# A second buffer for the kept values, neighbour products one tile further ahead, and a split row norm

**Profiler page.** The page is one execution under the profiler, slowest core; times in us unless marked ns, Lnnn a source line. Parts: engine busy times, 40 slices in busy tenths (PEclk is TensorE's granted clock), DMA queues, the critical chain, the costliest instruction groups (busy, mean ns, idle before and its releaser), DMA issues.

```text
span 2858.2 us, 41212 instructions
## 1 busy us (share of the span) xinstructions
PE 2701.9 (95%) x11968; PEld 1997.0 (70%) x11968; DVE 2185.6 (76%) x5101; ACT 1735.7 (61%) x3180; POOL 116.6 (4%) x170
## 2 busy tenths in 40 slices
PE   6699999999998499999999999999998999999997
PEld 4477777777785266666666666666666888888886
DVE  4678778778775888888988898889982477666773
ACT  4878878888874777777777777778743311111110
POOL 0000000000000001010011101010101000000000
PEclk9899999999998799999999999999999999999999
DMA  1121111111111011111011111111101022222220
GB/s 66 41 74 51 62 64 50 62 63 50 62 61 64 14 38 42 47 34 53 28 54 32 49 32 49 39 42 39 40 28 65 24 79 91 87 77 77 77 79 29
DMA packets 40599, 151.10 MB, mean 53 GB/s; under 512 B 5937, under 2 KB 19696, under 8 KB 40048
## 3 DMA queue, kind: packets, MB, share of 16 engines
q1 hardware_dynamic: 40432, 149.53, 15.2%
HBM read 142.70 MB, written 3.41 MB: 51 GB/s over the span
## 4 chain that ended last, share of the span: by engine, by line
PE 35%; DVE 35%; DVEq 15%; issue 10%; ACT 3%; DMA 1%; ACTq 1%; SPq 0%; POOL 0%; POOLq 0%
PE bank_l L664 10%; PE bank_t L659 10%; DVE cand L1032 6%; DVE a_buf L1023 6%; DVE tops L1267 5%; DVEq L979 5%; PE bank_s L530 5%; DVE a_buf L1099 4%; PE bank_xa L484 4%; DVEq L1234 2%; DVEq L1221 2%; DVE col_part L1242 1%; DVE ranked L1039 1%; DVEq L1244 1%; DVEq L1043 1%
## 5 line engine op out<-in xcount | busy, mean ns | idle before, releaser
L530 PE MATMUL bank_s<-fb,ring 128*128 128x512 f32 x1352 | 619.6, 594 | 0.0
L530 PEld LDWEIGHTS bank_s<-fb,ring 128*128 128x128 f32 x1352 | 252.4, 190 | 244.2 <-issue 234.7
L484 PE MATMUL bank_xa<-xs,tr 128*128 128x256 f32 x1352 | 325.6, 382 | 10.1 <-ACT tr L677 10.1
L530 PE MATMUL bank_s<-xs,ring 128*128 128x257 f32 x1352 | 330.0, 379 | 0.8 <-DMA ring<-in_adj_t 0.8
L484 PE MATMUL bank_xa<-xa,tr 128*128 128x256 f32 x1352 | 321.0, 379 | 0.0
L484 PEld LDWEIGHTS bank_xa<-xa,tr 128*128 128x128 f32 x1352 | 251.9, 189 | 86.3 <-issue 59.8
L659 PE MATMUL bank_t<-fb,e 128*128 128x258 f32 x1352 | 299.0, 380 | 1.3 <-ACT fb L677 1.3
L664 PE MATMUL bank_l<-xa,kq 128*128 128x257 f32 x1352 | 297.9, 379 | 2.1 <-DVE kq L1371 2.1
L914 ACT ACTIVATE a_buf<-a_buf 128x3328 f32<-128x3328 f32 x26 | 77.4, 2977 | 356.0 <-DVE a_buf L1364 356.0
L484 PEld LDWEIGHTS bank_xa<-xs,tr 128*128 128x128 f32 x1352 | 248.1, 189 | 59.4 <-ACT tr L677 28.5
L659 PEld LDWEIGHTS bank_t<-fb,e 128*128 128x128 f32 x1352 | 255.8, 189 | 40.2 <-issue 1.5
(11 more groups left out here) (217 smaller groups left out, 3910.4 us busy)
## 6 DMA issues: line engine op xcount, KB each, us to landing
ring<-in_adj_t SPq DMA_DIRECT2D x104, 832.0 KB, 4.6
e<-in_adj_t SPq DMA_DIRECT2D x52, 832.0 KB, 5.8
fb<-in_x SPq DMA_DIRECT2D x2, 1664.0 KB, 8.4
q_st<-kq SPq DMA_DIRECT2D x104, 32.0 KB, 3.1
kq<-in_x SPq DMA_DIRECT2D x26, 128.0 KB, 4.3
out<-stage SPq DMA_DIRECT2D x25, 128.0 KB, 1.7
kq<-in_u_all SPq DMA_DIRECT2D x1, 1536.0 KB, 6.6
ring<-in_rows SPq DMA_DIRECT2D x1, 384.0 KB, 3.6
```

Of the source, the lines that this page charges most:

```text
L484: last = mm(o, t[:, b * P:(b + 1) * P], other, start=start, stop=stop)
L530: last = mm(bank_s[:, 0:width], ring[:, half, b * P:(b + 1) * P], src[:, j * row:j * row + width], start=(j == 0), stop=(j == NT - 1))
```

**Timings so far.**

| | us |
|---|---|
| median of 3 runs | 2860.47 (2858.45 to 2863.25) |
| the profiled execution, its time | 2860.14 |
| the profiled execution, its span | 2858.2 |

**Task.**

```python
h = relu(layernorm(x))
n = N; S = adj + eye(n)
Rf = S / clip(S.sum(axis=1, keepdims=True), 1e-12)
Rb = S / clip(S.sum(axis=0), 1e-12)[:, None]
Xf = Xb = Xa = h; Z = 0
for s in range(2):
    logits = (Xa @ W1) @ W2 @ (Xa @ W3).T
    A = softmax(where(kept top-0.9 mass of the row, logits, -inf))
    Xf = Rf @ Xf; Xb = Rb @ Xb; Xa = A @ Xa
    Z = Z + Xf @ U1[s] + Xb @ U2[s] + Xa @ U3[s]
x = x + layernorm(h + Z) * gamma + beta
h = relu(layernorm(x))
# second layer, with adj_a = adj_b = adj
ta = adj @ h
attn_a, attn_b = sigmoid([ta, h] @ Wa.T + ba), sigmoid([ta, h] @ Wb.T + bb)
g = h @ W_sa
e = where(adj != 0, exp(-leaky_relu(s_left[:, None] + s_right[None, :])), 0)
x = x + sigmoid(attn_a * ((e / (e.sum(1) + 1e-5)) @ g) + attn_b * (adj @ (h @ W_gcnb) + b_gcnb))
```

**Modification.**

- `a_buf` becomes `a_bufs[2]`, taken by the tile's parity. The wait on the transposes moves to the head of VectorE's iteration and asks for those of tile k-2 (`a_free`). `junk`, which held results that nobody reads, goes; these are now written to the tile's `a_buf`. `drop_ties` (a rare branch) does without `junk`.
- `s_product` of tile 0 is issued ahead of the loop of tiles, and that of tile k+1 in iteration k. The loads of the adjacency, the copy out of `bank_s` and the column sums (`add_columns`) move one tile with it; step 1's scaled products get two buffers (`s_st`).
- The weights of the second layer are loaded ahead of the last three row loads, and prepared inside the last iteration (`late_weights`). The row norm is made for tiles 0 to 23 there, and for tiles 24 and 25 after two pairs of row tiles (`EARLY`) have been copied.
- VectorE waits for `xa_ready` of two tiles back before it releases a tile. `SCRATCH` falls from 1024 to 256.

The diff, cut; left out are only lines in which `a_buf` becomes `a_bufs[par]`, and `drop_ties`.

```diff
@@ -40,8 +40,9 @@
 FILL = ((1, 3, 4, 4, 4, 4, 2), (3, 3, 3, 3, 3, 3, 3, 2))
 SLACK = 4e-6
 WARM = 28
+EARLY = 2
 AHEAD = (1, 0)
-SCRATCH = 1024
+SCRATCH = 256
 
 
 FIRST = ((0.264, 2.558, -2.683), (0.143, 2.265, -2.499))
...
@@ -88,12 +89,13 @@
         xa = sb("xa", [P, NT * W])
         kq = [sb(f"kq{s}", [P, NP]) for s in range(2)]
         e_buf = [sb(f"e{i}", [P, NP]) for i in range(2)]
-        a_buf = sb("a_buf", [P, NP])
+        a_bufs = [sb(f"a_buf{i}", [P, NP]) for i in range(2)]
+        a_buf = a_bufs[0]
         ring = sb("ring", [P, 2, HALF * P])
         tr = [sb(f"tr{i}", [P, 4 * P]) for i in range(4)]
-        junk = sb("junk", [P, NP], U8)
         junk_act = sb("junk_act", [P, NP], I8)
         stage = sb("stage", [P, 6 * D])
+        s_st = [sb("s_st", [P, 2 * D]), stage[:, 2 * D:4 * D]]
 
         ident = sb("ident", [P, P])
         ones = sb("ones", [P, 1])
...
@@ -302,6 +304,18 @@
             iteration(NT - 1, 1, True, True, False)
             iteration(NT, 0, False, True, False)
 
+        def late_steps(eng, iteration, last_norm):
+
+            iteration(0, 0, True, False, True)
+            for first, end in ((0, EARLY), (EARLY, PAIRS - 1)):
+                with eng.Fori(first, end) as pr:
+                    iteration(2 * pr + 1, 1, True, True, True)
+                    iteration(2 * pr + 2, 0, True, True, True)
+                if first == 0:
+                    last_norm()
+            iteration(NT - 1, 1, True, True, False)
+            iteration(NT, 0, False, True, False)
+
 
         @block.sync
         def _(sp):
...
@@ -335,6 +349,8 @@
                     sp.dma_start(ring[:, half, :], adj_t[bass.ds(2 * k + half, 1), :, :].rearrange(
                         "a p n -> (a p) n")).then_inc(adj_in[half], 16)
 
+            load_adj(0, 0)
+
             def load_x_row(t):
 
                 sp.wait_ge(x1_ready, 1 + t)
...
@@ -350,13 +366,14 @@
                     sp.dma_start(u_sb, u_all).then_inc(u_in, 16)
                     sp.dma_start(gamma, rows[:, 0:D]).then_inc(ln_in, 16)
                     sp.dma_start(beta[0], rows[:, D:D + P]).then_inc(ln_in, 16)
+                    load_adj(1, 0)
 
                 def loads(k, par):
                     if real(k + 2):
                         sp.wait_ge(l_done, NL * (step * NT + k + 1))
                         load_q(step, k + 2, par)
-                    if real(k):
-                        load_adj(step, k)
+                    if real(k + 1):
+                        load_adj(step, k + 1)
                     if step == 1 and real(k - 3):
                         load_x_row(k - 3)
 
...
@@ -365,13 +382,15 @@
                 with sp.Fori(2, PAIRS - 1) as pr:
                     for u in range(2):
                         loads(2 * pr + u, u)
-                for k in range(NT - 2, NT if step == 0 else NT + 3):
+                for k in range(NT - 2, NT):
                     loads(k, k % 2)
             sp.wait_ge(adj_used, 4 * NT + 2)
             sp.dma_start(wh_sb, wh).then_inc(late_in, 16)
             sp.dma_start(wg_sb, wg).then_inc(late_in, 16)
             sp.dma_start(rows_sb, rows[:, 2 * D:5 * D]).then_inc(late_in, 16)
             sp.dma_start(gb_sb[:, :], gate_bias).then_inc(late_in, 16)
+            for k in range(NT, NT + 3):
+                load_x_row(k - 3)
 
             def load_full(k, par):
                 for half in range(2):
...
@@ -551,10 +570,11 @@
                                               j == 0, j == NT - 1) for j in range(4 * c, min(4 * c + 4, NT))])
 
                 def four_blocks(c):
-                    return [stage[:, (4 * c + b) * P:(4 * c + b + 1) * P] for b in range(4)]
+                    rows = (stage[:, 0:2 * D], s_st[par], stage[:, 4 * D:6 * D])[c]
+                    return [rows[:, b * P:(b + 1) * P] for b in range(4)]
 
                 def transpose_a(c):
-                    transpose_blocks(chunk_bank[c], [a_buf[:, j * P:(j + 1) * P]
+                    transpose_blocks(chunk_bank[c], [a_bufs[par][:, j * P:(j + 1) * P]
                                                      for j in range(4 * c, min(4 * c + 4, NT))])
 
                 pe.wait_ge(tr_ready, g + 2)
...
@@ -597,7 +617,7 @@
 
             for step in range(2):
                 def iteration(k, par):
-                    between = s_product(step, k) if real(k) else iter(())
+                    between = s_product(step, k + 1) if real(k + 1) else iter(())
 
                     def first_logits():
                         if real(k + 2):
...
@@ -622,6 +642,8 @@
                 logits(step, 1, 1, range(NL))
                 if step == 1:
                     pe.wait_ge(xb_ready, 1)
+                for _ in s_product(step, 0):
+                    pass
                 tiles(pe, iteration)
 
 
...
@@ -800,14 +822,14 @@
                     yield lambda: mass_below(par)
                 yield lambda: move_guess(step, moves - 1, par)
 
-            def out_of_s(step, k):
+            def out_of_s(step, k, par):
                 act.wait_ge(adj_used, 2 * (step * NT + k) + 4)
                 if step == 0:
                     copy(inv_sums[:, bass.ds(2 * k, 1)], bank_s[:, D:D + 1])
                     copy(fb[:, bass.ds(k * 2 * D + D, D)], bank_s[:, 0:D]).then_inc(s_ready, 1)
                 else:
-                    copy(stage[:, 2 * D:3 * D], bank_s[:, 0:D], inv_sums[:, bass.ds(2 * k, 1)])
-                    copy(stage[:, 3 * D:4 * D], bank_s[:, D:2 * D],
+                    copy(s_st[par][:, 0:D], bank_s[:, 0:D], inv_sums[:, bass.ds(2 * k, 1)])
+                    copy(s_st[par][:, D:2 * D], bank_s[:, D:2 * D],
                          inv_sums[:, bass.ds(2 * k + 1, 1)]).then_inc(s_ready, 1)
 
             def copy_last_chunk(step, k, par):
...
@@ -850,6 +872,14 @@
                 act.drain()
                 nc.scalar.activation(row, row, ACT.Identity, scale=root, bias=offset).then_inc(y_normed, 1)
 
+            def roots(count, rows):
+
+                act.wait_ge(stats_ready, count)
+                nc.scalar.activation(std[:, rows], std[:, rows], ACT.Ln)
+                act.drain()
+                nc.scalar.activation(rstd[:, rows], std[:, rows], ACT.Exp, scale=-0.5).then_inc(std_ready, 1)
+                act.wait_ge(rstd_ready, count)
+
             nc.scalar.preload_act_table_set("natural_log_exp_and_others")
             for step in range(2):
                 def iteration(k, par):
...
@@ -857,8 +887,8 @@
                     product = product_parts(step, k - 1, 1 - par) if real(k - 1) else iter(())
                     if real(k + 1) and not first(k):
                         copy_logits(step, k + 1, 1 - par, range(4))
-                    if real(k - 1):
-                        out_of_s(step, k - 1)
+                    if real(k) and not first(k):
+                        out_of_s(step, k, par)
                     if real(k - 2):
                         copy_last_chunk(step, k - 2, par)
                     if real(k + 1) and not first(k):
...
@@ -874,6 +904,9 @@
                             one()
                         if two:
                             two()
+                    if step == 1 and k is NT + 1:
+                        roots(2, slice(0, NT - 2))
+                        norm_relu(stage[:, 4 * D:5 * D], 0, x1_row(0)).then_inc(h_ready, 1)
                     if step == 1 and real(k - 2):
                         y_norm(k - 2)
 
...
@@ -883,14 +916,9 @@
                     part()
                 if step == 1:
                     act.wait_ge(xb_ready, 1)
+                out_of_s(step, 0, 0)
                 tiles(act, iteration)
 
-
-            act.wait_ge(stats_ready, 2)
-            nc.scalar.activation(std[:, :], std[:, :], ACT.Ln)
-            act.drain()
-            nc.scalar.activation(rstd[:, :], std[:, :], ACT.Exp, scale=-0.5).then_inc(std_ready, 1)
-            act.wait_ge(rstd_ready, 2)
 
             def h_product(k, par, begins, ends, ahead):
                 if ahead:
...
@@ -904,8 +932,7 @@
                     copy(hb[:, bass.ds(3 * (k - 1), 3)], of_hh[:, D:D + 3])
                     copy(slb[:, bass.ds((k - 1) * P, P)], of_sl[:, 0:P]).then_inc(hh_ready, 1)
 
-            norm_relu(stage[:, 4 * D:5 * D], 0, x1_row(0)).then_inc(h_ready, 1)
-            steps(act, h_product)
+            late_steps(act, h_product, lambda: roots(3, slice(NT - 2, NT)))
             act.drain().then_inc(sl_ready, 1)
 
 
...
@@ -937,9 +964,9 @@
             V.memset(signs[:, 1:2], 1.0)
             V.tensor_scalar(real_row[:, :], ident[:, P - 1:P], -1.0, 1.0, ALU.mult, ALU.add)
 
-            def copy_rows(first, h_first, keep_rows):
-
-                with dve.Fori(0, PAIRS) as pr:
+            def copy_rows(first, h_first, keep_rows, pairs=(0, PAIRS)):
+
+                with dve.Fori(*pairs) as pr:
                     for u in range(2):
                         k = 2 * pr + u
                         dve.wait_ge(h_ready, h_first + k + 1)
...
@@ -950,16 +977,16 @@
```

(110 more changed lines are left out.)

**Forecast.** TensorE was taken to bound step 0 and VectorE step 1, with tile periods unchanged. Gains of 11 + 9 + 9 = 29 us, and a little from fewer buffer waits, gave 2831 us, range 2819 to 2844.

**After the run.**

| | us |
|---|---|
| median before, four runs | 2859.82 (2858.45 to 2863.25) |
| median after, four runs | 2841.24 (2838.91 to 2842.84) |
| the profiled execution after, its time | 2839.66 |
| the profiled execution after, its span | 2837.8 |

A forecast was written before the change was run, and what follows sets the result against it.

The forecast's parts named there:

- the seam between the two steps: Start and end of step 0: a neighbour product fills TensorE's 22.3 us idle time, step 1 starts earlier; 11 us gained.
- the end of step 1: Last tile of step 1: VectorE releases tile 25 at about 2145, its transposes no longer waiting until 2154.1; 9 us gained.
- the row norm of the second layer: After step 1's last product: the first five row tiles no longer need tiles 24 and 25; 9 us gained.
- 23 us for VectorE's last tile: End of step 0: after tile 24 at 840, VectorE needs about 23 us for tile 25, releasing it at 863.5.
- its column sums were already made: End of step 0: tile 25 has its column sums already made, part of the claim of about 23 us on VectorE.
- The strongest alternative: Rival in the one-buffer run: the buffer's wait costs in every tile; 15 us or more slower; no chance given.
- VectorE, without its waits for the buffer, releases tile 25 at about 2145: End of step 1: release at about 2145, against transposes that waited until 2154.1 before; 9 us gained.
- About 10 us go: Behind step 1's last product: of TensorE's 11.1 us standing for weights and norm, about 10 us go.
- Less some 1 us: Row tiles of the second layer: joining the second part of the norm costs some 1 us.
- The way to the slower side: Both steps: reordered ScalarE queue makes TensorE wait 1.5 us more per tile, 78 us, about 2909 us; slower had chance 0.03.

**Why the prediction was right, and which of its terms were too large.**

The forecast was 2831 us, faster, in a range of 2819 to 2844; measured were 2841.2 us. The direction and the three places (the seam between the two steps, the end of step 1, the row norm of the second layer) were right. The sum was not: 29 us were forecast and 18.3 came (20.4 in the profiled executions, whose parts are used below). The measured time lies 2.8 us inside the slow end of the range: its width caught what two of the three terms had too much.

**The main cause** is at the end of step 0: the last tile is released by VectorE, and TensorE is free for it, early enough that step 1 starts 12.0 us sooner, of 20.4 in all. One neighbour product less lies in its last iteration, because one more is done in the idle time at the step's start, where TensorE's wait fell from 22.3 us to two waits of 5.4. VectorE, with a buffer of its own, releases the last tile at 862.3 instead of 869.0, in time for it: the last tile's transposes began 10.9 us earlier and step 1's first tile was released 12.0 us earlier. Forecast were 11, with 23 us for VectorE's last tile; it took 22.5. That its column sums were already made was no part of this: they still stand ahead of the tile, 3.7 us from 839.9 on, and the 22.5 us hold them. Neither the order nor the buffer does it alone. With one buffer put back VectorE waited 5.8 us for the transposes of tile 24, TensorE 5.2 us for VectorE, and the kernel was 12.6 us slower; with the old order put back VectorE released the tile at 863.4 but TensorE reached it at 873.9, behind a neighbour product, and the kernel was 16.6 us slower; with both put back it was no slower than with the old order alone (0.9992 and 0.9994 of the time before). Against the kernel with both put back, step 1's first release came 1.1 us earlier by the order alone, 1.3 us later by the buffers alone, and 9.1 us earlier by both. The time with one buffer holds more than this seam: step 1 began 8.0 us later, and VectorE then took 6.0 us more over step 1, where the trace shows no wait for the buffer; the cause of these 6.0 us stayed open. The strongest alternative, that the buffer pays in every tile, fell: the steady tiles of step 0 take 30.1 and 30.9 us by turns as before.

**The end of step 1** was forecast at 9 us and gave 4.0. The old order made the last tile's transposes wait behind a neighbour product, 6.5 us longer than VectorE's release asked; that wait went. The step that failed was "VectorE, without its waits for the buffer, releases tile 25 at about 2145", 2.5 us earlier than the 2147.5 of the trace before. There were no such waits to lose: the trace before shows VectorE waiting for the transposes in step 0 alone. In step 1 only gaps of some 0.18 us stood ahead of the write, 3.6 us in all, with nothing waited for. From its first to its last release VectorE took 1173.0 us before and 1173.5 after. The gaps went, but every second tile takes 45.79 us where it took 45.45: the trace shows 0.1 us more between the release and the next instruction and 0.33 us more within a row's statistics, with nothing waited for, against 0.1 us less ahead of the write; what makes it was not settled. The rest is the clock. TensorE now reaches the last tile 17.3 us too early. In this idle time its granted clock fell to 0.50, and stayed there for about 4 us behind it: from the last tile's transposes to the end of its products it took 22.5 us instead of 20.7. With products that nobody reads put into that idle time the clock stayed at 1.00 and the same stretch took 20.8.

**The row norm** was forecast at 9 us and gave 4.5. "About 10 us go" took nearly the whole idle time of 11.1 us for overlap; 8.4 us went up to the first row product, because 3.5 us of idle time stayed. I then blamed ScalarE's order for these; with row tile 1 normed earlier on ScalarE TensorE stood 3.0 us all the same, now visibly for VectorE, whose copy of row tile 0 stands behind the last tile's addition and statistics, and the time was that of the changed kernel. "Less some 1 us" for joining the second part of the norm was too little: the row tiles took 3.9 us more than before. The wait at the join is 2.2 us. Before the change too they began at a granted clock of 0.50 (from 2186 to 2190 us), behind the 11.1 us of idle time. How much the clock adds depends on the execution. In the changed kernel both waits (3.5 and 2.2 us) were followed by granted clock 0.50, here in the windows behind the first and the second:

```profile
2164.00:2166.00 2.00, 2.00 (x8) 1.66 (x7) 0.00 (x0) 0.00 (x0) 0.35 (x1) 0.50 1.02 420
...
2178.00:2180.00 2.00, 2.00 (x8) 1.72 (x7) 0.00 (x0) 0.00 (x0) 0.00 (x0) 0.50 0.00 0
```

The profiled kernel with one buffer had the same waits, 3.5 and 2.2 us, and kept its clock:

```profile
2178.00:2180.00 2.00, 2.00 (x14) 1.83 (x13) 0.11 (x1) 0.23 (x1) 0.64 (x1) 1.00 1.02 426
...
2190.00:2192.00 2.00, 2.00 (x14) 1.83 (x13) 0.00 (x0) 0.13 (x2) 0.00 (x0) 1.00 0.00 0
```

Its row tiles took 80.3 us from the transposes of row tile 1 to the final layer, those of the changed kernel 83.6, with the same waits: the 3.3 us go with the clock. With the norm put back into one piece the idle time was 11.5 us again and the kernel 5.7 us slower (8.0 us of idle time less 2.9 us in the row tiles give 5.1), so the split is worth 5 to 6 us here, not 9.

**The way to the slower side** was that the reordered queue of ScalarE makes TensorE wait 1.5 us more per tile, in both steps. It did not come: TensorE is busy 686.9 of 697 us in step 0 as before, 935.5 of 950 in step 1 instead of 938.2, where VectorE sets the pace and TensorE has time.

**What to carry to other kernels.**

At the seam of a pipeline two queues must both be early: taking work from one (the neighbour product out of the last iteration) and freeing the other (the second buffer) started step 1 9.1 us earlier together and at most 1.1 us apart, so such parts are to be tried together before one is thrown away. Read their worth at the seam as well as in the total: an edit here moved VectorE's step 1 by up to 6 us with no wait to show for it. Before a wait is counted as a gain, look in the trace whether it is there in that stage. Where steady work is bound by another engine, count a reordering only at the start and the end, and there count who arrives second. Idle time of TensorE that is moved, not filled, costs again behind itself: put useful products there, and don't count short overlaps at their full length.

**What the runs showed of the hardware.**

**A short wait may or may not cost the clock.** Waits of 2.2 and 3.5 us were followed by granted clock 0.50 in the changed kernel and in that with the old order put back (row tiles 83.6 and 83.7 us), and by 1.00 in the kernel with one buffer and in that with both put back (80.3 us each). The changed kernel's times spread from 2838.91 to 2842.84 us, and its two fastest runs have the higher mean clocks (0.983 and 0.985 against 0.982 and 0.982). The Trainium skill, in "TensorE: Matmul & The Clock Gate", section "What's actually happening", says that the clock has just these two levels, and that the number of slow products differs between runs of one kernel. The traces agree: stretches stand at 0.50 or 1.00, and only windows across a change lie between.

**A GpSimd instruction can hold a tiny VectorE instruction.** In a tile of step 1 of the changed kernel (timeline, both engines):

```profile
1819.72 0.72 POOL L453 TENSOR_TENSOR xs<-xs,wqk 128x256 f32 x1 [7.70 <-DMA kq<-in_x]
1819.81 0.64 DVE L1040 TENSOR_TENSOR guess<-f_num,f_den 128x1 f32<-128x1 f32 x1
```

The VectorE instruction takes 0.16 us in the median; here it began 0.09 us behind GpSimd's and ended with it. Of the 52 of its kind, four took 0.57 to 0.72 us, each from within a GpSimd instruction to its end; before the change the longest took 0.161 us, so the change moved the two onto each other in some tiles. The Trainium skill, in "SBUF — State Buffer", section "Who interferes with whom", calls the port pair that the two engines share an exclusive lock; 0.64 us instead of 0.16 us, to the end of the other instruction, agrees with that.
